# Second attention of a graph network: gathers in 53 fixed steps of 15 chunks, with a second buffer, in place of 50 tiles' steps of 17

**Profile.** The page is one execution under the profiler, slowest core; times in us unless marked ns, Lnnn a source line. Parts: engine busy times, 40 slices in busy tenths (PEclk is TensorE's granted clock), DMA queues, the critical chain, the costliest instruction groups (busy, mean ns, idle before and its releaser), DMA issues. The chain is left out here.

```text
span 3138.8 us, 56933 instructions
## 1 busy us (share of the span) xinstructions
PE 2190.7 (70%) x13200; PEld 1958.7 (62%) x13201; DVE 1669.4 (53%) x4625; ACT 975.6 (31%) x2742; POOL 1523.8 (49%) x1476
## 2 busy tenths in 40 slices
PE   5333339994656676667667667776576899999997
PEld 3332239983455555555555556565465899999997
DVE  4464536665634444434434434454357676666664
ACT  2222227772411111111111111111122565555663
POOL 1356644441054555555555554565521355555554
PEclk9655569997867777767667676777765999999999
DMA  7212233333432333332332332333244233223322
GB/s 178 73 52 63 72 114 117 110 106 130 161 84 74 84 84 86 85 83 76 86 85 75 87 84 72 88 94 87 77 108 145 65 66 69 64 50 83 64 47 34
DMA packets 193934, 271.38 MB, mean 86 GB/s; under 512 B 73899, under 2 KB 147478, under 8 KB 193746
## 3 DMA queue, kind: packets, MB, share of 16 engines
q0 software_dynamic: 83248, 203.73, 25.0%
q1 hardware_dynamic: 109865, 66.28, 7.7%
q10 hardware_dynamic: 776, 0.89, 0.1%
HBM read 202.82 MB, written 69.72 MB: 87 GB/s over the span
## 5 line engine op out<-in xcount | busy, mean ns | idle before, releaser
L2070 POOL DMA_INDIRECT at_G<-h_as,at_idx x850 | 808.3, 951 | 771.5 <-issue 394.6
L2274 PE MATMUL at_pAgg<-at_G,at_OH 128*128 128x260 f32 x1700 | 580.3, 515 | 144.5 <-DVE at_ACC L2122 95.7
L2274 PEld LDWEIGHTS at_pAgg<-at_G,at_OH 128*128 128x128 f32 x1700 | 441.3, 266 | 248.1 <-DVE at_G L2104 125.1
L2214 ACT ACTIVATE at_OT<-at_pTr 128x384 f32<-128x384 f32 (+1 forms) x300 | 129.7, 471 | 1002.0 <-remote 572.2
L2267 PE MATMUL at_pAd<-at_cur,at_OT 128*128 128x8 f32 x1700 | 290.7, 307 | 157.8 <-ACT at_OT L2214 143.6
L2267 PEld LDWEIGHTS at_pAd<-at_cur,at_OT 128*128 128x128 f32 x1700 | 287.2, 262 | 171.3 <-ACT at_OT L2214 155.3
L1731 ACT ACTIVATE e_full<-e_pH,g_bias_hidden 128x256 f32<-128x256 f32 x640 | 323.0, 505 | 117.0 <-PE e_pH L1614 73.9
L2104 DVE TENSOR_TENSOR at_G<-at_G,at_pIds 128x1536 f32<-128x1536 f32 x150 | 249.8, 1666 | 156.0 <-ACT at_pIds L2221 121.5
L1612 PE MATMUL e_pH<-e_xT_high,e_WA_high 128*128 128x256 f32 x1072 | 310.5, 290 | 12.8 <-ACT e_hT_high L1732 8.5
L1492 POOL DMA_INDIRECT out_dram<-e_ob,e_to x108 | 184.2, 1705 | 259.8 <-DVE e_ob L1888 133.3
L1614 PE MATMUL e_pH<-e_xT_high,e_WA_low 128*128 128x256 f32 x1072 | 301.4, 281 | 0.0
(11 more groups left out here) (357 smaller groups left out, 4258.4 us busy)
## 6 DMA issues: line engine op xcount, KB each, us to landing
e_xs<-slot_rows SPq DMA_DIRECT2D x54, 257.0 KB
at_G<-h_as,at_idx POOLq DMA_INDIRECT x850
b_rows<-expert_out SPq DMA_DIRECT2D x14, 896.0 KB, 6.9
g_raw_first<-in_L_ffn_W_dram POOLq DMA_DIRECT2D x8, 1024.0 KB, 7.8
g_raw_last<-in_L_ffn_W_dram POOLq DMA_DIRECT2D x8, 1024.0 KB
gate_rows<-b_Y SPq DMA_DIRECT2D x7, 924.0 KB, 4.2
xt_ar<-a_og SPq DMA_DIRECT2D x7, 910.0 KB, 4.4
h_as<-b_og SPq DMA_DIRECT2D x7, 910.0 KB, 4.2
```

The costliest lines, as they stand in the source:

```text
L2070: gp.indirect_dma_start(G[j][:, c, :], None, K.T1, bass.IndirectOffsetOnAxis(ap=idx[j][:, c:c + 1], axis=0)).then_inc(gathered[j], 16)
L2274: last = nc.tensor.matmul(pAgg[:, 0:DIM + 4], OH[j][:, c, :], G[j][:, c, :], start=(j == 0 and c == 0), stop=(j == NJ - 1 and c == CHUNKS[ ...
```

**Old kernel.**

| | us |
|---|---|
| median of 3 runs | 3135.83 |
| lowest and highest | 3119.12, 3141.36 |
| the profiled execution, and its span | 3140.42, 3138.8 |
| PE busy in the span | 2190.7 (70%) |
| DVE busy | 1669.4 (53%) |
| POOL busy | 1523.8 (49%) |
| ACT busy | 975.6 (31%) |
| mean granted clock of PE, share of full | 0.787 |

**Task.**

```python
x = x + _L0_gnn_ref(_layernorm(x), edge_index, ...)   # first attention
x = x + _L0_ffn_ref(_layernorm(x)[None], ...)[0]      # 6 experts, top 2
x = x + _L1_gnn_ref(_layernorm(x), edge_index, ...)   # second attention
x = x + _L1_ffn_ref(_layernorm(x)[None], ...)[0]      # 8 experts, top 2

# _L1_gnn_ref, with one loop edge added for every node
h = (x @ W).reshape(n, HEADS, OUT_C)
a_src = jnp.einsum('nhc,hc->nh', h, att_src)
a_dst = jnp.einsum('nhc,hc->nh', h, att_dst)
e = a_src[src] + a_dst[dst]
e = jnp.where(e > 0, e, 0.2 * e)
ex = jnp.exp(e - segment_max(e, dst)[dst])
alpha = ex / (segment_sum(ex, dst)[dst] + 1e-16)
out = segment_sum(alpha[:, :, None] * h[src], dst)
return relu(out.reshape(n, HEADS * OUT_C) + bias)
```

**Change tried.** The edges are no longer cut by destination tile. One stream of 53 steps of 15 chunks (three groups of 5) runs over all edges; step 0 holds only the 2 chunks of remaining edges. The destinations of a step begin at any node (BASE), and 128 destinations from there are a window; a step whose edges reach further has another window over the same gathered rows. PSUM sums of a window go to an SBUF tile (ScalarE), are moved to their two node tiles by two matmuls with a shifted one-hot (moves), and are added to K.NUM, which holds sums for all 49 tiles and is filled with the projection's own rows in the stage before. Tiles whose edges are all summed are finished in settle_tiles. All indices and destinations are loaded once. G has two buffers of a whole step, weighed rows go to another buffer M, and GpSimd asks for group j of a step when the rows of the step two before are weighed, VectorE has copied the indices, and group j of the step before has landed. The calculation of the step table in the first stage is made anew (one row for each step). In shortened form:

```diff
-CHUNKS = (6, 6, 5)
-OFFS = (0, 6, 12)
+CHUNKS = (5, 5, 5)
+OFFS = (0, 5, 10)
 ALL = sum(CHUNKS)
+SE = ALL * P
+WHOLE = EDGES // SE
+REST = -(-(EDGES - WHOLE * SE) // P)
+STEPS = WHOLE + 1
+PAD = WHOLE * SE + REST * P - EDGES
 DEPTH = 4
-SE = sum(CHUNKS) * P
+RINGS = 2
 GRAN = 32
 NGRAN = EDGES // GRAN
-HALF = -(-NGRAN // 2)
+SEG = SE // GRAN
 EROWS = 125
 ECOLS = EDGES // EROWS
 GPR = ECOLS // GRAN
-SEG = SE // GRAN
-MAXSTEPS = -(-NGRAN // SEG)
...
+        with ExitStack() as middle:
+            K.NUM = middle.enter_context(nc.sbuf_tensor("g_sums", [P, TILES + 1, DIM + 8], F32))
+            K.ESRC = middle.enter_context(nc.sbuf_tensor("g_edge_src", [P, STEPS + RINGS, ALL], I32))
+            K.EDST = middle.enter_context(nc.sbuf_tensor("g_edge_dst", [P, STEPS, ALL], F32))
+            project(K, "b0", "combine", gat_weights=(L1_gnn_W, L1_gnn_att_src, L1_gnn_att_dst))
+            attention(K, L1_gnn_bias)
...
+                    for to, start in ((K.ESRC, K.SRCP), (K.EDST, K.DSTP)):
+                        sp.dma_start(to[:, 1:STEPS, :], start[0:WHOLE * SE].rearrange("(s p c) -> p s c", p=P, c=ALL)).then_inc(K.edges_in, 16)
+                        sp.dma_start(to[:, 0, 0:REST], start[WHOLE * SE:EDGES + PAD].rearrange("(p c) -> p c", p=P)).then_inc(K.edges_in, 16)
...
+        G = sb("G", [P, RINGS, ALL, DIM + 4])
+        M = [sb(f"M{j}", [P, CHUNKS[j], DIM + 4]) for j in J]
...
+        cur = sb("cur", [P, DEPTH, 8])
+        part = sb("part", [P, DIM + 4])
+        moves = sb("moves", [P, 2 * P])
...
+        def landed(eng, s, j):
+
+            first = 16 * REST if j == 0 else 0
+            if not isinstance(s, int) or s >= 0 and s * CHUNKS[j] + first > 0:
+                eng.wait_ge(gathered[j], s * (16 * CHUNKS[j]) + first)
...
+                sp.wait_ge(adm_ready, 1)
+                sp.dma_start(K.ADM[0:TILES * P, :].rearrange("(t p) k -> p t k", p=P), adm[:, :, :]).then_inc(adm_out, 16)
+                sp.wait_ge(adm_out, 16)
...
             def _(gp):
                 lift(gp, lifts)
-                n, s0 = tile_steps(gp, TILES - 1)
-                with gp.Fori(0, gp.snap(s0 + n)) as s:
+                def gather(s, b, j, now):
+                    landed(gp, s - 1, j)
+                    if not isinstance(s, int):
+                        gp.sem_inc(passed, 1)
+                    for c in range(OFFS[j], OFFS[j] + (CHUNKS[j] if not isinstance(s, int) or s > 0 else REST if j == 0 else 0)):
+                        gp.indirect_dma_start(G[:, b, c, :], None, K.T1, bass.IndirectOffsetOnAxis(ap=now[:, c:c + 1], axis=0)).then_inc(gathered[j], 16)
+                def step(s, b):
+                    used = field(gp, s - (RINGS - 1) if isinstance(s, int) else gp.snap(s - (RINGS - 1)), 1, 1, STEPS * TILES)
+                    gp.wait_ge(sources_kept, s - (RINGS - 1))
+                    gp.sem_inc(passed, 1)
                     for j in J:
-                        gp.wait_ge(src_kept[j], s + (1 + (DEPTH if j == NJ - 1 else 0)))
-                        freed(gp, agg_done[j], s)
+                        gp.wait_ge(msg_ready, gp.snap(used * NJ + j))
                         gp.sem_inc(passed, 1)
-                        for c in range(CHUNKS[j]):
-                            gp.indirect_dma_start(G[j][:, c, :], None, K.T1,
-                                                  bass.IndirectOffsetOnAxis(ap=idx[j][:, c:c + 1], axis=0)).then_inc(gathered[j], 16)
+                        gather(s, b, j, source[:, b, :])
+                gp.wait_ge(K.edges_in, 64)
+                for s in range(RINGS):
+                    for j in J:
+                        gather(s, s, j, K.ESRC[:, s, :])
+                with gp.Fori(1, STEPS // RINGS) as i:
+                    for b in range(RINGS):
+                        step(gp.snap(i * RINGS + b), b)
+                for s in range(STEPS // RINGS * RINGS, STEPS):
+                    step(s, s % RINGS)
...
+                def sources(s, j, a, z):
+
+                    if isinstance(s, int):
+                        return G[:, s % RINGS, OFFS[j]:OFFS[j] + CHUNKS[j], a:z]
+                    return G[:, bass.ds(v.snap(s % RINGS), 1), OFFS[j]:OFFS[j] + CHUNKS[j], a:z].rearrange("p o c k -> p (o c) k")
...
+                def keep_sources(s):
+                    to = source[:, s % RINGS, :] if isinstance(s, int) else source[:, bass.ds(v.snap(s % RINGS), 1), :].rearrange("p o c -> p (o c)")
+                    at = K.ESRC[:, s + RINGS, :] if isinstance(s, int) else K.ESRC[:, bass.ds(v.snap(s + RINGS), 1), :].rearrange("p o c -> p (o c)")
+                    V.tensor_copy(to, at).then_inc(sources_kept, 1)
+                def weigh(s, w, j):
                     c = CHUNKS[j]
-                    v.wait_ge(ex_ready, s * NJ + j + 1)
-                    rows = G[j][:, :, 0:DIM].rearrange("p c (h k) -> p c h k", h=HEADS)
+                    v.wait_ge(ex_ready, w * NJ + j + 1)
                     ex = pEx[j][:, 0:4 * c].rearrange("p (c h o) -> p c h o", h=HEADS, o=1).to_broadcast([P, c, HEADS, CH])
-                    V.tensor_tensor(rows, rows, ex, ALU.mult).then_inc(msg_ready, 1)
-                def first_group(ch, s):
-                    one_hots(s, 0)
-                    one_hots(s, 1)
-                    scores(ch, s, 0)
-                    weigh(s, 0)
-                def other_groups(ch, s):
-                    one_hots(s, 2)
-                    scores(ch, s, 1)
-                    weigh(s, 1)
-                    scores(ch, s, 2)
-                    weigh(s, 2)
-                def absorb(s):
-                    freed(v, agg_done[NJ - 1], s)
-                    V.tensor_tensor(ACC[:, :], ACC[:, :], pAgg[:, 0:DIM + 4], ALU.add).then_inc(acc_done, 1)
-                    freed(v, acc_done, s)
-                def finalize(ch, t):
-                    ch.link(V.tensor_scalar(rec[:, :], ACC[:, DIM:DIM + 4], 1e-30, None, ALU.add))
+                    V.tensor_tensor(M[j][:, :, 0:DIM].rearrange("p c (h k) -> p c h k", h=HEADS),
+                                    sources(s, j, 0, DIM).rearrange("p c (h k) -> p c h k", h=HEADS), ex, ALU.mult).then_inc(msg_ready, 1)
+                def add_part(w, t, half):
+                    v.wait_ge(moved, w * 2 + half)
+                    added_before(v, w, half)
+                    v.sem_inc(passed, 1)
+                    to = K.NUM[:, bass.ds(v.snap(t + half), 1), 0:DIM + 4].rearrange("p o d -> p (o d)")
+                    V.tensor_tensor(to, to, pMove[:, 0:DIM + 4], ALU.add).then_inc(added, 1)
+                def window(s, w, again, t):
+                    ch = Chain(v, chain, w * WINDOW)
+                    ids = K.iota[:, 0:P]
+                    if again:
+                        ch.link(V.tensor_scalar(TI, TI, float(P), None, ALU.add))
+                    else:
+                        at = K.BASE[:, s:s + 1] if isinstance(s, int) else K.BASE[:, bass.ds(s, 1)]
+                        ch.link(V.tensor_scalar(TI, ids, at, None, ALU.add))
+                    one_hots(s, w, 0)
+                    one_hots(s, w, 1)
+                    scores(ch, s, w, 0)
+                    weigh(s, w, 0)
+                    if t is not None:
+                        add_part(w, t, 0)
+                    one_hots(s, w, 2)
+                    scores(ch, s, w, 1)
+                    weigh(s, w, 1)
+                    if t is not None:
+                        add_part(w, t, 1)
+                    at = K.SHIFT[:, s:s + 1] if isinstance(s, int) else K.SHIFT[:, bass.ds(s, 1)]
+                    V.tensor_scalar(moves[:, :], K.iota[:, 0:2 * P], at, None, ALU.is_equal).then_inc(moves_made, 1)
+                    scores(ch, s, w, 2)
+                    if not again:
+                        keep_sources(s)
+                    weigh(s, w, 2)
+                    assert ch.n == WINDOW
...
+                def settle_tiles(s, w):
+
+                    t0, t1 = field(v, s, 4, 0, TILES), field(v, s, 5, 0, TILES)
+                    with v.If(t1 > t0):
+                        added_before(v, w, 2)
+                        v.sem_inc(passed, 1)
+                        with v.Fori(t0, t1) as t:
+                            settle(t)
...
+                    own = K.NUM[:, 0:TILES, 0:DIM].rearrange("p t (h k) -> p t h k", h=HEADS)
+                    ch.mark(V.tensor_tensor(own, own, exs[:, :, :].rearrange("p t (h o) -> p t h o", o=1).to_broadcast([P, TILES, HEADS, CH]), ALU.mult))
...
+                def step(s):
+                    n, w0 = windows(v, s)
+                    if isinstance(s, int) and s == 0:
+                        window(s, 0, False, None)
+                    else:
+                        previous = s - 1 if isinstance(s, int) else v.snap(s - 1)
+                        window(s, w0, False, field(v, previous, 2, 0, TILES - 1))
+                        settle_tiles(previous, w0)
                     with v.If(n > 1):
+                        last = field(v, s, 2, 0, TILES - 1)
```

(129 more changed lines are left out.)

343 lines of the change are left out of this document (128 added, 215 removed).

**After the run.** New time over old: 1.1236, so slower.

| | us |
|---|---|
| before, median of 10 runs (lowest, highest) | 3131.59 (3102.77, 3143.85) |
| after, median of 10 runs (lowest, highest) | 3517.55 (3504.47, 3531.83) |
| ratio after to before, 95% interval | 1.1236 [1.1202, 1.127] |
| span of the profiled execution, before and after | 3138.8, 3508.4 |

A forecast was written before the change was run, and what follows sets the result against it. The second attention was taken as bound by its gathers: 53 steps of 22 us, 1,166 us instead of 1,460, plus some 15 us of new work, save about 275 us, giving 2,860 us, range 2,730 to 3,010.

The forecast's parts named there:

- The number of gathers (782, not 850): Second attention: the change asks for 782 gathers instead of 850, with indices and destinations resident.
- their 0.95 us with 0.30 us between: Second attention: GpSimd is busy 951 ns in each gather and starts the next 0.30 us later.
- the end of the waits for TensorE to give a buffer back: Second attention: a second buffer of G lets GpSimd run a step ahead; these waits were 208.3 us before.
- VectorE's work in a step: Second attention: 13.7 x 15 / 17 plus two additions and a comparison, about 13 us a step.
- TensorE's at 19: Second attention: TensorE's work, 17.9 us for 15 chunks, about 19 us a step with the two moves.
- 22 us a step: Second attention: time taken for each of 53 steps, 1,166 us in all instead of 1,460 us.
- floor of 18.8 us for GpSimd's issue: Second attention: least time to issue a step's gathers, 15 x 1.25 = 18.8 us, 994 us for 53 steps.
- the stops: Second attention: VectorE's chain with TensorE and ScalarE keeps stops despite double buffering; one before a score was 13.95 us.
- The other side: Second attention: one-step order, single M and landing waits keep long stops; 28.5 us a step, about 3,200 us; slower 0.06.

**Why the prediction was wrong.**

**The main cause.** The changed kernel took 3517.55 us, 1.124 of the kernel before, because GpSimd now issues the 15 gathers of a step in one unbroken run of 18.4 us. During a long run TensorE's signals reach the other engines late: here 70 of 104 of those of the destination matmuls, all released 2.7 to 3.0 us after the last gather. VectorE stood 11.3 us before the first score of a step. With nothing changed but a wait for the landing of each group of five before the next is asked for, the kernel fell from 1.124 to 1.018 of the kernel before and a step from 34.6 to 27.2 us; with only 3 gathers in a step and all else as it was, it was 27.0 us, so nearly all that a run can cost is gone. The long run costs 34.6 - 27.0 = 7.6 us in each of 52 steps, 395 us; in the step looked at, one signal alone was 7 us late.

**What held.** The number of gathers (782, not 850), their 0.95 us with 0.30 us between, and the end of the waits for TensorE to give a buffer back all came as foretold. VectorE's work in a step was put at 13 us (29.2 x 94.53 / 200 is 13.8, not 13.7, for a step before; nothing hangs on it) and measured 12.7 in the version with few gathers; TensorE's at 19, and measured 154.69 / 200 x 27.0 = 20.9 us.

**The step that failed first: 22 us a step.** The prediction had a floor of 18.8 us for GpSimd's issue and 19 us of work for TensorE, and took 22 us for a step, which leaves 3 us for the waits of the chain, a figure that it did not derive. Without any long run of gathers the chain alone takes 27.0 us. VectorE builds one-hots, TensorE turns them, ScalarE copies, TensorE multiplies, VectorE scores, ScalarE takes the exponential: one window at a time, with one buffer for each of these, so VectorE's 4.4, 4.3 and 3.1 us of waits for TensorE, ScalarE and its own register loads add to its 12.7 us of work. 27.0 - 22 is 5.0 us a step, 260 us in 52.

**The step that failed second: the stops.** The prediction named a stop of 13.95 us of VectorE in the kernel before and said that double buffering would not remove such stops, but put it down to the chain and left it in the same 22 us. About half of it came from the gathers: the destination matmuls that it waited for had ended at 1,342.7 us, 6.7 us into the stop, but their signal was recorded at 1,349.9, 7.2 us late and 0.7 us after the last gather of a run of eleven (1,348.21 + 0.95 us). Giving GpSimd a second buffer removed the waits that had broken its runs, which were 6 and 11 gathers, and made them 15. The two misses, 395 + 260 = 655 us, are nearly the whole distance from 2,860 to 3,517.55 us (658 us).

**The other side had the direction but not the reason.** The case given against the forecast, long stops kept, 28.5 us a step and 3,200 us, named the single buffer of weighed rows and the wait for landings. The wait for the same group's landing of the step before never held GpSimd (15 gathers follow at 0.30 us), and more waits for landings made the kernel faster.

**Rivals that fell.** Rows that come late: the last rows of the step had been asked for 26 us before VectorE stopped (1,394.4 and 1,420.8 us), and nothing was moved for 14 us in between; added landings would have made it worse. The moved bytes: with rows of 16 bytes instead of 1,040, at 1 GB/s instead of 60, the kernel took 1.126 of before, as with full rows (1.124). The longer chain by itself: it is real, but the step without a run of gathers is 27.0 us. A slower TensorE: its granted clock between 1,300 and 1,500 us was 0.68 in the changed kernel and 0.71 before, and its work in a step was 19.7 us (113.71 / 200 x 34.6), less than the 20.9 us of the quick step with 3 gathers. The time at which the gathers start: 9 us earlier in the step, other signals were late (those of the sums, up to 13.3 us), VectorE's own register instructions took 0.7 us each, and the kernel took 1.126 of before. Code loading was one more. The Trainium skill, on the page "Runtime: NRT & Kernel Launch", section "Instruction fetch mechanics", says that a taken branch to code outside the window held makes the engine wait for a fetch. The trace shows no such fetch in the loop; its table of queues from 1,000 to 2,600 us of the changed kernel has no row for the instruction queues:

```profile
q0 software_dynamic: 33349, 92.52, 21.4%
q1 hardware_dynamic: 6480, 0.19, 0.2%
```

**Why the kernel before gained as well.** With landings awaited inside its step it took 0.984 of itself, a step of 27.2 instead of 29.6 us, and VectorE's waits before its scores fell from 9.3 to 7.0 us a step. Its runs stayed 6 and 11 gathers long; the pause inside a step grew from at most 2.2 us to 2.6 us, a full landing, and other groups form the run of 11. Which of the two helped was not separated. The changed kernel with breaks stands at 1.018: the new structure, once freed of the delay, had nothing to give over the old one. Both then take 27.2 us a step, and the new one has 53 steps against 50: 82 us of the 107 us between 3132.94 and 3025.67 us, on the same chip.

**What stays open.** How a long run delays the signals. The profile models the ends of matmuls, so it can't be told whether the signal alone is late or TensorE's last instructions are. The slow register instructions of VectorE say that more than the signals is held up. Whether the number of rows in a gather or the pace of the issue counts was not tried. What a break must be is argued, not isolated: steps of mostly 5 and 10 gathers took 33.5 us with pauses of 0.6 to 2.0 us and steps of 5 and 10 took 29.0 us with the landing awaited (2.5 to 2.7 us), but the gathers also started at other points of the step. Every execution of this case has a recorded span and clock, so none is known to have run without the profiler's recording; whether the recording of events takes part in the delay was not tried either. The version with 3 gathers and the one with 16 bytes a row were executed once each, the others at least four times.

**What to carry to other kernels.**

Letting a software-issued gather queue run far ahead is not free: look at how long its runs are, and whether the other engines' waits end just after a run does. If they do, break the run by waiting for a landing every five or so gathers; here that gave back 9%. A short pause is not such a break: with pauses of 0.6 to 2.0 us after the fifth gather in most steps, a step still took 33.5 us. And before a second buffer is priced, price the chain it leaves: the sums of work of each engine (13, 19 and 18.8 us here) say little about a step whose engines wait for each other in turn (27 us).

**What the runs showed of the hardware.**

Waits of the profile that are put down to "remote" or "issue" can be signals that were recorded late: in the changed kernel 70 of 104 recorded signals of the destination matmuls came over 1 us, up to 9.9 us, after the matmul's modelled end, and none of 135 with 3 gathers in a step. VectorE's own signals were recorded within 12 ns of the instruction's end in the kernels before and after. In long runs register instructions took about 0.7 us instead of 0.02 to 0.2 us: 163 of VectorE's fused register operations took over 0.4 us between 900 and 2,650 us, against none before. Between 1,000 and 2,200 us, the instructions of VectorE's sequencer that took over 0.6 us add up to 89.5 us in the changed kernel and to 150.7 us where the gathers start earlier, and there is none with 3 gathers in a step or with a landing awaited after the first group. SyncE's show it before the change too: 155 took 0.65 to 0.76 us before, 277 after, 2 with 3 gathers in a step.

One instruction of VectorE can hold GpSimd's gathers back. Timeline of the kernel after, ahead of the first step:

```profile
857.38 13.22 DVE L2229 TENSOR_TENSOR g_sums<-g_sums,at_exs 128x12544 f32<-128x12544 f32 x1 [0.43 <-ACT at_exs L2280]
858.33 13.09 POOL L2075 DMA_INDIRECT at_G<-h_as,g_edge_src  x1 [0.30 <-issue]
```

The Trainium skill, page "SBUF — State Buffer", section "SBUF: two separate sides", says that a VectorE operation with two inputs in SBUF and a GpSimd operation that reads SBUF exclude each other: the one that starts second waits until the first has ended. The trace agrees: both operands of the multiplication lie in SBUF, the gather reads its indices there, and it took 13.09 us instead of 0.95 and ended 0.82 us after the multiplication. Small operations do it too, as two lines of the kernel before show:

```profile
1317.94 0.42 DVE L2131 TENSOR_TENSOR at_res<-at_res,at_bias 128x256 f32<-128x256 f32 x1
1318.07 1.12 POOL L2070 DMA_INDIRECT at_G<-h_as,at_idx  x1 [0.31 <-issue]
```

All 13 gathers of the kernel before that took over 1.0 us between 1,000 and 2,200 us had started during such an operation. The weighings in the loop, which read one operand from PSUM, did nothing of the kind: in the kernel after, the 765 gathers took 940 to 962 ns.
